# A graph network's first stage: the copies of transposed x, the second bias and a store change engines

## The chip, the cores and the metric

The kernel runs on one core of a Trainium2 chip. The metric is the device time of one execution in microseconds (us). Before the change the median of three runs is 1718.7 us.

## What is computed

50000 nodes with 128 features each, 18750 edges sorted by destination, all in fp32. The reference, cut to what matters:

```
def spline_conv(x, src, dst, u, W, root, bias):
    h = einsum('nd,kdo->kno', x, W)                       # two products per node
    msg = (1 - u) * h[0][src] + u * h[1][src]             # one message per edge
    agg = segment_sum(msg, dst) / max(count(dst), 1)      # mean per destination
    return agg + x @ root + bias

x1 = spline_conv(x,  src, dst, u, W1, root1, b1)
x2 = spline_conv(x1, src, dst, u, W2, root2, b2)
y  = layernorm(x + x2)
out = layernorm(y + message_mlp_and_node_mlp(y, edge_attr, u_glob))
```

The kernel never forms x2 in one place. Its first stage computes x1 and z = x + x1 @ root2; its second stage adds to z the means of the second convolution's messages (and, somewhere, the bias b2), and normalises.

## The kernel before

**Three stages.** `first_phase` makes the first convolution's messages, x1 and z; `second_phase` makes the second convolution's messages, sums them onto z and normalises to y; `third_phase` does the two multilayer perceptrons. Each is one pass over 98 groups. In a step c every engine handles edge group g = c (256 edges) and node group n = c - LAG (512 nodes; LAG is 8 in the first stage), so that messages are stored some steps before the nodes that they go to. `run_steps` writes out the steps: 24 are unrolled, then a hardware loop runs 8 steps a round, then the last ones are unrolled. The last 8 steps of a stage have nodes and no edges.

**Order.** Each engine runs its own instruction list in the order written; engines meet at semaphores. Names such as s_xT count groups, and `wait_ge(s_xT, n.done(1))` waits until group n is counted.

**A step of the first stage, as each engine has it.** TensorE (`tensor`): transposes x of group n into PSUM bank 3 (L675), transposes the gathered rows of the edges (L310), forms the root product of group n-1 in three passes of split numbers (L277, of nodeT_hi and nodeT_lo) and adds the window sums (L694), forms the edge products of group g-1 (L320), transposes x1T of group n-2 (L704) and multiplies it by root2 into bank 7 (L708). ScalarE (`scalar`): scales half of the messages (L337), copies x1 out of bank 6 (L722), xT out of bank 3 (L727), the edges' rows (L329), adds b1 to x1T (L734), and issues the stores of x1 and z (L462). VectorE (`vector`): adds bank 7 and xT to z (L757), mixes the messages (L349), makes the one-hot matrix (L470), the low part of the windows (L542) and of xT (L766). GpSimd (`gpsimd`): issues two indirect gathers (L373), subtracts window starts (L662), copies the high part of the windows (L538) and of xT, nodeT_hi (L665). SyncE (`sync`): stores the messages (L383), loads x (L452) and three windows of messages (L430), each in a DMA of its own.

**Node order.** The nodes of a group lie in xT and x1T as (u j), u of 4 and j of 128; z is stored as (t j u). The function

```
def in_order(t):
    return t.rearrange("p t (j u) -> p u (t j)", u=U)
```

is the view that turns one into the other: read through it, neighbours of the inner index lie 4 fp32 elements (16 bytes) apart. Before the change VectorE writes z through it, in the instruction that adds x.

**The bias b2.** In the second stage TensorE begins each group with a bf16 product of ones and b2_rows (L816), b2 in three bf16 parts, and then adds the transposed z (L819) and the window sums (L823). The parts are made once by VectorE in `weights_low` (L1392 to L1403), which stands in the first stage's step 4.

Of the kernel before, what the change touches and what calls it, by code (L numbers as in the profile page):

```python
# [6 lines left out]
ALU = mybir.AluOpType  # L7
# [7 lines left out]
P = 128  # L15
D = 128
# [73 lines left out]
def build(nc, x, src, dst, edge_attr, edge_weight, W1, root1, b1, W2, root2, b2,  # L90
# [33 lines left out]
    with ctx:  # L124
# [93 lines left out]
        b2_bc = sb("b2_bc", [P, D])  # L218
        b2_part = sb("b2_part", [P, 3, D], BF16)
        b2_left = sb("b2_left", [P, 2, D])  # L220
        b2_rows = sb("b2_rows", [P, U, D], BF16)
        ones = sb("ones", [P, P], BF16)
# [327 lines left out]
        def sum_messages(table):  # L550
# [6 lines left out]
            def node_group(number, first):  # L557
                with nc.Block() as block:
                    @block.sync
                    def _(sp):  # L560
                        sp.dma_start(edges, table[0:P, 0:D]).then_inc(s_in, 16)
                        sp.dma_start(ends[:, 0:2], messages[0][0:P, DEST - 1:ROW]).then_inc(s_in, 16)
                        with sp.Fori(1, EDGE_TILES) as k:
                            at = sp.snap(k * P)
                            sp.wait_ge(s_mm_all, k)
                            sp.dma_start(edges, table[bass.ds(at, P), 0:D]).then_inc(s_in, 16)
                            sp.dma_start(ends[:, 0:2], messages[0][bass.ds(at, P), DEST - 1:ROW]).then_inc(s_in, 16)
                        sp.wait_ge(s_all, 1)
                        sp.dma_start(tile_nodes(table, first + SUMMED)[:, :, 0:D], total[:, :, 0:D]).then_inc(s_out, 16)
                        sp.wait_ge(s_out, 16)  # L570
# [49 lines left out]
        def first_phase():  # L620
# [4 lines left out]
            s_xT = sem("nodes1_xT_copied")  # L625
            s_hi = sem("nodes1_xT_high_ready")
# [12 lines left out]
            def sync(sp, edges, nodes):  # L639
                joined = edges and nodes  # L640
                def step(g, n):
                    e.store(sp, g.back(3))
                    load_nodes(sp, n.back(-3), x, four_nodes, s_x, s_T)
                    load_windows(sp, n.back(-2), messages[0], window1, s_win, s_ag, e.s_put if joined else None)
                run_steps(sp, LAG, 0, step, edges, nodes)
                if edges:
                    all_stored(sp, e.s_put, 4)

            def gpsimd(pool, edges, nodes):
                top = pool.to_reg(N - 1)  # L650

                def step(g, n):
                    if not g.static or g.back(-2).number >= EARLY:
                        e.gather(pool, g.back(-2), top)
                    elif edges and g.back(-2).number == EARLY - 1:
                        fetch_sources(pool, g.back(-3), e.s_idx, e.s_T)
                    if n.real():
                        if n.follows(2):
                            pool.wait_ge(s_ag, n.back(2).done(1))
                        pool.wait_ge(s_xT, n.done(1))  # L660
                        pool.wait_ge(s_win[n.slot(4)], n.landed(16 * windows(edges and nodes)[0], 4))
                        pool.tensor_tensor(rel_all[:, bass.ds(n.number * W, W)], window1[:, n.slot(4), 0:W, DEST],  # L662
                                           starts[:, bass.ds(n.number * W, W)], ALU.subtract)
                        high_windows(pool, n, window1, edges and nodes)
                        pool.tensor_copy(nodeT_hi[:, n.slot(2), :], xT[:, n.slot(4), :]).then_inc(s_hi, 1)  # L665
                run_steps(pool, LAG, 0, step, edges, nodes)

            def tensor(pe, edges, nodes):
                def step(g, n):
# [29 lines left out]
                    if n2.real():  # L699
                        pe.wait_ge(s_x1T, n2.done(1))  # L700
                        if n2.follows(1):
                            pe.wait_ge(s_x1, n2.back(1).done(1))
                        for u in range(U):
                            mm = pe.transpose(tiles(bank[6])[:, u, :], x1T[:, n2.slot(2), u * P:(u + 1) * P], ident[:, :])  # L704
                        mm.then_inc(s_T1, 1)
                        if n2.follows(1):
                            pe.wait_ge(s_z, n2.back(1).done(1))
                        pe.matmul(bank[7][:, :], r2[:, :], x1T[:, n2.slot(2), :], start=True, stop=True).then_inc(s_r2, 1)  # L708
                run_steps(pe, LAG, 2, step, edges, nodes)

            def scalar(act, edges, nodes):
                joined = edges and nodes
                def step(g, n):
# [9 lines left out]
                    if n.real():  # L723
                        if n.follows(4):
                            act.wait_ge(s_z, n.back(4).done(1))
                        act.wait_ge(s_T, n.done(1))
                        act.activation(xT[:, n.slot(4), :], bank[3][:, :], ACT.Copy).then_inc(s_xT, 1)  # L727
# [8 lines left out]
                    store_nodes(act, n.back(4), z_tab, four_nodes, z, s_z, s_pz, placed=True)  # L736
                run_steps(act, LAG, 4, step, edges, nodes)
                if nodes:
                    all_stored(act, s_px1, 4)
                    all_stored(act, s_pz, 4)  # L740

            def vector(dve, edges, nodes):
# [3 lines left out]
                def step(g, n):  # L746
# [6 lines left out]
                    if n3.real():  # L753
                        if n3.follows(4):
                            dve.wait_ge(s_pz[n3.slot(4)], n3.back(4).landed(16, 4))
                        dve.wait_ge(s_r2, n3.done(1))
                        dve.tensor_tensor(in_order(z[:, n3.slot(4), :, :]), tiles(bank[7]),  # L757
                                          xT[:, n3.slot(4), :].rearrange("p (u j) -> p u j", u=U), ALU.add).then_inc(s_z, 1)
                    e.mixed(dve, g.back(2), u_mean if joined else u_all)
                    if n.real():  # L760
                        iota, count = (node_iota_u, W) if joined else (tile_iota_u, U)

                        dve.wait_ge(s_hi, n.done(1))
                        make_onehot(dve, n, every_window(iota[:, :, :].rearrange("p u q -> p (u q)"), count), s_ag, onehot_r, joined)
                        low_windows(dve, n, window1, joined)
                        dve.tensor_tensor(nodeT_lo[:, n.slot(2), :], xT[:, n.slot(4), :], nodeT_hi[:, n.slot(2), :], ALU.subtract).then_inc(s_lo, 1)  # L766
# [7 lines left out]
        def second_phase(first):  # L774
# [29 lines left out]
            def tensor(pe, edges, nodes):  # L804
# [3 lines left out]
                def step(g, n):  # L808
                    e.transposes(pe, g)
                    if n.real():  # L810
# [5 lines left out]
                        pe.matmul(sums[:, :], ones[:, :], b2_rows[:, :, :].rearrange("p u f -> p (u f)"), start=True, stop=False)  # L816
                        pe.wait_ge(s_x[n.slot(4)], n.landed(16, 4))
                        for u in range(U):
                            pe.matmul(tiles(sums)[:, u, :], node_in[:, n.slot(8), u, :], ident[:, :], start=False, stop=False, is_transpose=True)  # L819
# [330 lines left out]
        s_b2 = sem("b2_step")  # L1150
# [3 lines left out]
        with nc.Block() as block:  # L1154
# [18 lines left out]
            def _(act):  # L1173
                act.wait_ge(s_src, 32)
                for t, w in ((w1[:, :, :], W1.rearrange("k d o -> d k o")), (r1[:, :], root1), (r2[:, :], root2),
# [94 lines left out]
            def _(dve):  # L1270
# [4 lines left out]
                dve.memset(ones[:, :], 1.0)  # L1275
                dve.memset(b2_rows[:, :, :], 0.0)
# [94 lines left out]
        def rows_of_y(dve):  # L1371

            every = slice(None), slice(None), slice(None)
            dve.tensor_scalar(src_row[every], src_all[every], FULL * NODES, FULL * NODES - FIRST_LAST, ALU.is_ge, ALU.mult).then_inc(s_b2, 1)
            dve.wait_ge(s_b2, 6)
            dve.tensor_tensor(src_row[every], src_row[every], src_all[every], ALU.add).then_inc(s_b2, 1)
            dve.wait_ge(s_b2, 7)
            dve.tensor_scalar(src_tile[every], src_row[every], 7, U - 1, ALU.logical_shift_right, ALU.bitwise_and).then_inc(s_b2, 1)
            dve.tensor_scalar(src_y[every], src_row[every], P - 1, 2, ALU.bitwise_and, ALU.logical_shift_left).then_inc(s_b2, 1)
            dve.wait_ge(s_b2, 9)  # L1380
            dve.tensor_tensor(src_y[every], src_y[every], src_tile[every], ALU.bitwise_or).then_inc(s_b2, 1)
            dve.tensor_scalar(src_row[every], src_row[every], -NODES, None, ALU.bitwise_and).then_inc(s_b2, 1)
            dve.wait_ge(s_b2, 11)
            dve.tensor_tensor(src_y[every], src_y[every], src_row[every], ALU.bitwise_or).then_inc(s_y_rows, 1)

        def weights_low(dve):
# [5 lines left out]
            dve.tensor_copy(b2_part[:, 0, :], b2_bc[:, :]).then_inc(s_b2, 1)  # L1392
            dve.wait_ge(s_b2, 1)
            dve.tensor_tensor(b2_left[:, 0, :], b2_bc[:, :], b2_part[:, 0, :], ALU.subtract).then_inc(s_b2, 1)
            dve.wait_ge(s_b2, 2)
            dve.tensor_copy(b2_part[:, 1, :], b2_left[:, 0, :]).then_inc(s_b2, 1)
            dve.wait_ge(s_b2, 3)
            dve.tensor_tensor(b2_left[:, 1, :], b2_left[:, 0, :], b2_part[:, 1, :], ALU.subtract).then_inc(s_b2, 1)
            dve.wait_ge(s_b2, 4)
            dve.tensor_copy(b2_part[:, 2, :], b2_left[:, 1, :]).then_inc(s_b2, 1)  # L1400
            dve.wait_ge(s_b2, 5)
            for k in range(3):
                dve.tensor_copy(b2_rows[32 * k:32 * k + 1, :, :], b2_part[32 * k:32 * k + 1, k, :].unsqueeze(1).to_broadcast([1, U, D]))  # L1403
# [87 lines left out]
```

## Time and profile before

| what | value |
|---|---|
| median of 3 runs (1716.4 to 1724.92) | 1718.7 us |
| the profiled execution: its time, its span | 1720.27 us, 1718.4 us |
| busy share: TensorE, VectorE, ScalarE, GpSimd | 92%, 70%, 60%, 62% |
| root2 products (first stage's node work), first and last start | 78.6 us, 486.0 us |
| window sums of the second stage, first and last start | 526.6 us, 845.7 us |
| third stage's first transposes | 852.2 us |
| mean DMA rate over the span | 193 GB/s |

The span goes from the first to the last instruction, and the execution's time lies 1.87 us above it. Engines are called PE (TensorE), PEld (its weight loads), DVE (VectorE), ACT (ScalarE), POOL (GpSimd) and SP (SyncE); a trailing q is the engine's DMA issue. L708 is line 708. A matmul row's duration includes the time that its last columns take through the array, so that following rows overlap; the distance between starts tells how long the engine was held. An fp32 matmul has two rows, one for each half of the weights.

### The profile page before, as it was taken

Reading aid. Unit: us, or ns where it says so; the run is one execution under the profiler, and the core shown is the slowest. Engines: PE = TensorE matmul, PEld = TensorE weight load, DVE = VectorE, ACT = ScalarE, POOL = GpSimd, SP = SyncE. Lnnn points to the kernel's source line nnn. Section 1 sums busy time; section 2 is a strip of 40 time slices with the busy share of each in tenths; the row PEclk is TensorE's granted clock in tenths of the full one; section 3 lists DMA queues with packets and bytes.
Section 4 is the critical chain, followed back from the end, with each engine's and each line's share of the span. In section 5 each row is a group of like instructions: output and inputs, shape, how many; then the busy total and the mean of one; then the engine's idle time right before and its main releaser. Section 6 shows DMA issues by size and latency. Waiting matters only on the chain. (4 is left out here: it accounts for less than half of the span.)

```text
span 1718.4 us, 43435 instructions
## 1 busy us (share of the span) xinstructions
PE 1583.7 (92%) x10776; PEld 1400.4 (81%) x10812; DVE 1203.2 (70%) x3790; ACT 1031.6 (60%) x2555; POOL 1070.5 (62%) x1502
## 2 busy tenths in 40 slices
PE   1799999999958999999579999999999999999996
PEld 1587777777737888888479999999999999999985
DVE  2677777777736988889546666666666666666665
ACT  0366666666535777777535666666666666666655
POOL 5588888888458888773086555555555555555421
PEclk9899999999988999999989999999999999999999
DMA  2599999999937999999654444444444444444431
GB/s 75 135 291 293 291 293 289 290 289 293 280 134 229 305 292 302 291 301 285 211 145 120 132 131 131 135 134 134 135 133 131 131 130 130 130 135 136 122 108 53
DMA packets 342698, 330.94 MB, mean 193 GB/s; under 512 B 41840, under 2 KB 257842, under 8 KB 342610
## 3 DMA queue, kind: packets, MB, share of 16 engines
q1 hardware_dynamic: 264034, 187.07, 37.6%
q10 hardware_dynamic: 59760, 104.30, 18.0%
q0 software_dynamic: 18816, 38.57, 8.7%
q8 instruction: 34, 0.56, 0.1%
q14 instruction: 54, 0.44, 0.1%
HBM read 188.31 MB, written 141.46 MB: 192 GB/s over the span
## 5 line engine op out<-in xcount | busy, mean ns | idle before, releaser
L946 POOL TENSOR_TENSOR node_in<-node_in,b2b_bc 128x512 f32<-128x512 f32 x98 | 127.6, 1302 | 343.2 <-PE banks L980 343.2
L373 POOL DMA_INDIRECT erows<-in_x_dram,src_now x196 | 236.3, 1205 | 47.7 <-issue 44.9
L373 POOL DMA_INDIRECT erows<-x_tab,src_now x196 | 215.1, 1098 | 51.9 <-issue 40.7
L513 ACT ACTIVATE std<-mv,eps 128x4 f32<-128x4 f32 x196 | 58.1, 296 | 292.6 <-DVE mv L504 266.3
L373 POOL DMA_INDIRECT erows<-y_tab,src_now x196 | 202.1, 1031 | 46.4 <-issue 40.7
L320 PE MATMUL banks<-w,rowsT 128*128 128x256 f32 x784 | 212.8, 396 | 4.8 <-DVE mess_rows L349 4.8
L337 ACT ACTIVATE part<-banks,omu_mean 128x128 f32<-128x128 f32 x392 | 122.6, 364 | 146.5 <-PE banks L320 137.8
L1106 DVE TENSOR_TENSOR aggT_lo<-banks,aggT_hi 128x512 fp32r<-128x512 f32 x98 | 67.8, 692 | 150.2 <-ACT aggT_hi L1063 150.2
L533 ACT ACTIVATE done<-val,nmr,rstd 128x128 f32<-128x128 f32 x392 | 160.9, 490 | 0.0
L320 PEld LDWEIGHTS banks<-w,rowsT 128*128 128x128 f32 x784 | 139.6, 199 | 16.6 <-issue 5.2
L349 DVE SCALAR_TENSOR_TENSOR mess_rows<-banks,u_mean,part 128x128 f32<-128x128 f32 x392 | 119.0, 346 | 47.7 <-ACT part L337 39.2
L1032 PE MATMUL banks<-w2b,node_hid 128*128 128x128 f32 x784 | 151.4, 275 | 1.0 <-DVE val L1102 1.0
L1033 PE MATMUL banks<-w2b,node_hid 128*128 128x128 f32 x784 | 151.7, 275 | 0.0
L533 ACT ACTIVATE done<-banks,nmr,rstd 128x128 f32<-128x128 f32 x392 | 148.0, 473 | 1.4 <-DVE nmr L523 1.2
L823 PE MATMUL banks<-window_rows,onehot 128*128 128x128 f32 x1176 | 148.6, 277 | 0.0
L823 PEld LDWEIGHTS banks<-window_rows,onehot 128*128 128x128 f32 x1176 | 140.3, 193 | 0.0
L470 DVE TENSOR_TENSOR onehot_r<-node_iota_u,rel_all 128x528 fp32r<-128x528 f32 x98 | 70.1, 715 | 97.9 <-POOL nodeT_hi L665 97.9
L1090 DVE TENSOR_TENSOR edgeT_lo<-banks,edgeT_hi 128x512 fp32r<-128x512 f32 x98 | 67.8, 692 | 95.0 <-ACT edgeT_hi L1046 95.0
L1032 PEld LDWEIGHTS banks<-w2b,node_hid 128*128 128x128 f32 x784 | 126.1, 191 | 9.9 <-ACT node_hid L1071 1.1
L1071 ACT ACTIVATE node_hid<-banks,c_col 128x512 f32<-128x512 f32 x196 | 123.3, 681 | 4.6 <-PE banks L277 4.6
L310 PE MATMUL banks<-ident,erows 128*128 128x128 f32 x392 | 78.6, 284 | 45.7 <-issue 23.6
L734 ACT ACTIVATE x1T<-banks,b_col 128x512 f32<-128x512 f32 x98 | 67.4, 688 | 86.6 <-PE banks L694 86.6
(193 smaller groups left out, 4900.1 us busy)
## 6 DMA issues: line engine op xcount, KB each, us to landing
window_rows<-messages SPq DMA_DIRECT2D x588, 64.0 KB, 2.0
node_in<-in_x_dram SPq DMA_DIRECT2D x98, 256.0 KB, 4.3
x_tab<-val ACTq DMA_DIRECT2D x98, 256.0 KB, 4.2
z_tab<-done ACTq DMA_DIRECT2D x98, 256.0 KB
node_in<-z_tab ACTq DMA_DIRECT2D x98, 256.0 KB
y_tab<-done ACTq DMA_DIRECT2D x98, 256.0 KB
node_in<-y_tab SPq DMA_DIRECT2D x98, 256.0 KB
out_dram<-done SPq DMA_DIRECT2D x98, 256.0 KB, 2.5
```

What stands on the lines that cost most here:

```text
L310: mm = pe.transpose(bank[0][:, v * P:(v + 1) * P], erows[:, g.slot(8), v, :], ident[:, :])
L320: mm = pe.matmul(both, rowsT[:, g.slot(2), v * P:(v + 1) * P], self.w[:, :, :].rearrange("p k o -> p (k o)"), start=True, stop=True)
L337: a = act.activation(part0[:, g.slot(2), v, :], bank[1 + g.slot(2)][:, v * 2 * D:v * 2 * D + D], ACT.Copy, scale=at_group(weights, g)[:, v ...
L349: d = dve.scalar_tensor_tensor(out=self.buffer[:, g.slot(4), v, 0:D], in0=bank[1 + g.slot(2)][:, v * 2 * D + D:(v + 1) * 2 * D], scalar=at ...
L373: pool.indirect_dma_start(erows[:, g.slot(8), v, :], None, table, IndirectOffsetOnAxis(ap=src_now[:, g.slot(8), v:v + 1], axis=0), bounds_ ...
L470: return dve.tensor_tensor(out[:, n.slot(2), 0:count * width].rearrange("p (t q) -> p t q", t=count), iota, rel.unsqueeze(2).to_broadcast( ...
L533: a = act.activation(done[:, k, t, :], self.values[k][:, t, :], ACT.Identity, bias=nmr[:, k, t:t + 1], scale=rstd[:, k, t:t + 1])
L823: mm = pe.matmul(tiles(sums)[:, u, :], onehot[:, n.slot(2), k * P:(k + 1) * P], window[:, n.slot(4), t, :], start=False, stop=((t, u, k) = ...
L946: pool.tensor_tensor(node_in[:, n.slot(8), :, :], node_in[:, n.slot(8), :, :], b2b_bc[:, :].unsqueeze(1).to_broadcast([P, U, D]), ALU.add) ...
L1032: pe.matmul(tiles(bank[7])[:, u, :], node_hid[:, n2.slot(2), 0, u * P:(u + 1) * P], w2b[:, 0, :], start=True, stop=False)
L1033: mm = pe.matmul(tiles(bank[7])[:, u, :], node_hid[:, n2.slot(2), 1, u * P:(u + 1) * P], w2b[:, 1, :], start=False, stop=True)
L1071: act.activation(node_hid[:, n1.slot(2), m, :], bank[5 + m][:, :], ACT.Relu, bias=c2_col[:, m:m + 1]).then_inc(s_hr, 1)
```

## The change

Five edits. ScalarE now makes both copies of the transposed x from bank 3, nodeT_hi and xT, after an added wait for the sums of group n-2; GpSimd no longer copies nodeT_hi nor waits for xT. VectorE waits for GpSimd's window copy before the one-hot matrix and for xT only before nodeT_lo. TensorE writes the root2 product through `in_order`, and VectorE's addition reads it contiguously, adds b2 (a column now, one feature to a partition) and reads xT with neighbours 128 elements apart. SyncE issues the store of z, after the windows of the same step. The bf16 product of the second stage, the three bf16 parts of b2 and their tiles go away; the first transposition of z starts the sums. (A line in the fallback for unsorted inputs changes too; it is not run here.)

```
@@ sync, first stage
                     load_windows(sp, n.back(-2), messages[0], window1, s_win, s_ag, e.s_put if joined else None)
-                run_steps(sp, LAG, 0, step, edges, nodes)
+                    store_nodes(sp, n.back(4), z_tab, four_nodes, z, s_z, s_pz, placed=True)
+                run_steps(sp, LAG, 4, step, edges, nodes)
...
+                if nodes:
+                    all_stored(sp, s_pz, 4)
@@ gpsimd, first stage
-                        pool.wait_ge(s_xT, n.done(1))
...
-                        high_windows(pool, n, window1, edges and nodes)
-                        pool.tensor_copy(nodeT_hi[:, n.slot(2), :], xT[:, n.slot(4), :]).then_inc(s_hi, 1)
+                        high_windows(pool, n, window1, edges and nodes).then_inc(s_wh, 1)
@@ tensor, first stage
-                        pe.matmul(bank[7][:, :], r2[:, :], x1T[:, n2.slot(2), :], start=True, stop=True).then_inc(s_r2, 1)
+                        pe.matmul(in_order(tiles(bank[7])), r2[:, :], x1T[:, n2.slot(2), :].rearrange("p (u j) -> p u j", u=U),
+                                  start=True, stop=True).then_inc(s_r2, 1)
@@ scalar, first stage
+                        if n.follows(2):
+                            act.wait_ge(s_ag, n.back(2).done(1))
...
                         act.wait_ge(s_T, n.done(1))
+                        act.activation(nodeT_hi[:, n.slot(2), :], bank[3][:, :], ACT.Copy)
                         act.activation(xT[:, n.slot(4), :], bank[3][:, :], ACT.Copy).then_inc(s_xT, 1)
...
-                    store_nodes(act, n.back(4), z_tab, four_nodes, z, s_z, s_pz, placed=True)
@@ vector, first stage
-                        dve.tensor_tensor(in_order(z[:, n3.slot(4), :, :]), tiles(bank[7]),
-                                          xT[:, n3.slot(4), :].rearrange("p (u j) -> p u j", u=U), ALU.add).then_inc(s_z, 1)
+                        dve.scalar_tensor_tensor(out=z[:, n3.slot(4), :, :].rearrange("p t (j u) -> p (t j) u", u=U),
+                                                 in0=bank[7][:, :].rearrange("p (j u) -> p j u", u=U), scalar=b2_col[:, :],
+                                                 in1=xT[:, n3.slot(4), :].rearrange("p (u j) -> p j u", u=U),
+                                                 op0=ALU.add, op1=ALU.add).then_inc(s_z, 1)
...
-                        dve.wait_ge(s_hi, n.done(1))
+                        dve.wait_ge(s_wh, n.done(1))
                         make_onehot(dve, n, ...)
                         low_windows(dve, n, window1, joined)
+                        dve.wait_ge(s_xT, n.done(1))
                         dve.tensor_tensor(nodeT_lo[:, n.slot(2), :], xT[:, n.slot(4), :], nodeT_hi[:, n.slot(2), :], ALU.subtract).then_inc(s_lo, 1)
@@ tensor, second stage
-                        pe.matmul(sums[:, :], ones[:, :], b2_rows[:, :, :].rearrange("p u f -> p (u f)"), start=True, stop=False)
...
-                            pe.matmul(tiles(sums)[:, u, :], node_in[:, n.slot(8), u, :], ident[:, :], start=False, stop=False, is_transpose=True)
+                            pe.matmul(tiles(sums)[:, u, :], node_in[:, n.slot(8), u, :], ident[:, :],
+                                      start=(u == 0), stop=False, is_transpose=True)
@@ start of the program and weights_low
-                             (b2_bc[:, :], b2.partition_broadcast(P)),
+                act.dma_start(b2_col[:, :], b2.rearrange("(m p) -> p m", p=P), allow_slow_non_contiguous=True).then_inc(s_w, 16)
-                dve.memset(ones[:, :], 1.0)
-                dve.memset(b2_rows[:, :, :], 0.0)
-            dve.tensor_copy(b2_part[:, 0, :], b2_bc[:, :]).then_inc(s_b2, 1)
...
-            for k in range(3):
-                dve.tensor_copy(b2_rows[32 * k:32 * k + 1, :, :], b2_part[32 * k:32 * k + 1, k, :].unsqueeze(1).to_broadcast([1, U, D]))
```

## Rows read from the trace of the kernel before

**Rows 1.** Windows: length, busy time (and instructions) by engine, clock, DMA share, GB/s
```profile
129.00:430.00 301.00, 300.39 (x1754) 238.03 (x1753) 230.59 (x492) 186.60 (x422) 265.90 (x421) 1.00 0.95 291
560.00:780.00 220.00, 206.21 (x1507) 187.58 (x1530) 196.30 (x867) 164.99 (x533) 179.15 (x208) 1.00 0.98 297
900.00:1600.00 700.00, 700.00 (x5155) 655.13 (x5154) 475.23 (x1480) 433.73 (x983) 381.33 (x502) 1.00 0.46 132
```

**Rows 2.** TensorE timeline of an early step: start us, us, line, operation
```profile
95.41 1.02 PE L708 MATMUL banks<-x1T,r 128*128 128x512 f32 x2
96.27 0.60 PE L675 MATMUL banks<-ident,node_in 128*128 128x128 f32 x4
...
96.84 0.48 PE L277 MATMUL banks<-nodeT_hi,r_hi 128*128 128x512 f32 x1
97.16 0.40 PE L277 MATMUL banks<-nodeT_hi,r_lo 128*128 128x512 f32 x1
97.40 0.40 PE L277 MATMUL banks<-nodeT_lo,r_hi 128*128 128x512 f32 x1
...
99.61 0.59 PE L708 MATMUL banks<-x1T,r 128*128 128x512 f32 x1
```

**Rows 3.** DMA queues and issues, 130 to 430 us
```profile
messages<-mess_rows SPq DMA_DIRECT2D x70, 129.0 KB, 3.3
```

**Rows 4.** TensorE timeline, a later step
```profile
197.34 1.02 PE L708 MATMUL banks<-x1T,r 128*128 128x512 f32 x2
...
198.86 0.50 PE L277 MATMUL banks<-nodeT_hi,r_hi 128*128 128x512 f32 x1
```

**Rows 5.** Waits, 130 to 430 us: us in total, times, longest
```profile
DVE onehot_r L470 <- POOL nodeT_hi L665: 70.4, 70, 1.8
...
PEld banks L277 <- DVE nodeT_lo L766: 2.4, 10, 0.8
```

**Rows 6.** GpSimd timeline, the same later step
```profile
197.16 1.49 POOL L373 DMA_INDIRECT erows<-in_x_dram,src_now  x1 [0.16 <-issue]
...
201.47 1.49 POOL L373 DMA_INDIRECT erows<-in_x_dram,src_now  x1 [0.16 <-issue]
```

**Rows 7.** TensorE timeline near the end of the first stage
```profile
474.58 0.50 PE L277 MATMUL banks<-nodeT_hi,r_hi 128*128 128x512 f32 x1 [0.38 <-DVE nodeT_lo L766]
...
478.10 0.50 PE L277 MATMUL banks<-nodeT_hi,r_hi 128*128 128x512 f32 x1 [0.19 <-DVE nodeT_lo L766]
```

**Rows 8.** Groups by line, 100 to 450 us: count, busy us, mean ns
```profile
L757 DVE TENSOR_TENSOR done<-banks,node_hid 128x512 f32<-128x512 f32 x82 | 88.7, 1082 | 0.2
...
L708 PE MATMUL banks<-x1T,r 128*128 128x512 f32 x164 | 84.0, 594 | 0.0
...
L665 POOL CAST nodeT_hi<-node_hid 128x512 fp32r<-128x512 f32 x82 | 49.8, 607 | 0.0
L727 ACT ACTIVATE node_hid<-banks 128x512 f32<-128x512 f32 x82 | 49.2, 600 | 23.7 <-PE banks L675 22.2 <-issue 1.4
```

**Rows 9.** ScalarE timeline, the same later step
```profile
200.56 0.69 ACT L734 ACTIVATE x1T<-banks,b_col 128x512 f32<-128x512 f32 x1 [0.79 <-PE banks L694]
...
201.17 0.40 ACTq L462 DMA_DIRECT2D z_tab<-done  x1
```

**Rows 10.** Waits of the SyncE queue, 130 to 430 us
```profile
SPq L383 <- DVE mess_rows L349: 28.8, 44, 1.4
```

**Rows 11.** Groups by line, TensorE, 560 to 760 us
```profile
L816 PE MATMUL banks<-b_rows,ones 128*128 128x512 bf16 x38 | 14.5, 382 | 7.2 <-DMA window_rows<-messages 5.5 <-DVE onehot L470 1.3
```

**Rows 12.** Timeline of the start, all engines, 53 to 67 us
```profile
53.89 0.40 DVE L1392 CAST b_part<-b_bc 128x128 bf16<-128x128 f32 x1
...
56.52 0.16 DVE L1405 TENSOR_TENSOR c_col<-banks,b2a_col 128x2 f32<-128x2 f32 x1
...
59.44 0.76 PE L320 MATMUL banks<-w,rowsT 128*128 128x256 f32 x1 [4.81 <-DVE mess_rows L349]
...
66.85 0.19 POOL L662 TENSOR_TENSOR rel_all<-window_rows,starts 128x3 f32<-128x3 f32 x1 [11.28 <-DMA window_rows<-messages]
```

More of the change, by code:

```diff
@@ L217, in build @@
         b1_col = sb("b1_col", [P, 1])
[L218 to L222, printed above, removed]
+        b2_col = sb("b2_col", [P, 1])
         one = sb("one", [1, 1])
@@ L568, in _ @@
                         sp.wait_ge(s_all, 1)
-                        sp.dma_start(tile_nodes(table, first + SUMMED)[:, :, 0:D], total[:, :, 0:D]).then_inc(s_out, 16)
+                        sp.dma_start(tile_nodes(table, first + SUMMED), total[:, :, 0:table.shape[1]]).then_inc(s_out, 16)
                         sp.wait_ge(s_out, 16)
@@ L624, in first_phase @@
             s_T = sem("nodes1_x_transposed")
-            s_xT = sem("nodes1_xT_copied")
-            s_hi = sem("nodes1_xT_high_ready")
+            s_xT = sem("nodes1_xT_and_high_copied")
+            s_wh = sem("nodes1_window_nodes_and_high_ready")
             s_lo = sem("nodes1_xT_low_windows_low_onehot_ready")
@@ L739, in scalar @@
                     all_stored(act, s_px1, 4)
-                    all_stored(act, s_pz, 4)
             def vector(dve, edges, nodes):
@@ L1149, in build @@
         s_sa = sem("sources_ready")
-        s_b2 = sem("b2_step")
+        s_yr = sem("rows_of_y_step")
         s_y_rows = sem("rows_of_y_ready")
@@ L1373, in rows_of_y @@
             every = slice(None), slice(None), slice(None)
[L1374 to L1383, printed above, removed]
+            dve.tensor_scalar(src_row[every], src_all[every], FULL * NODES, FULL * NODES - FIRST_LAST, ALU.is_ge, ALU.mult).then_inc(s_yr, 1)
+            dve.wait_ge(s_yr, 1)
+            dve.tensor_tensor(src_row[every], src_row[every], src_all[every], ALU.add).then_inc(s_yr, 1)
+            dve.wait_ge(s_yr, 2)
+            dve.tensor_scalar(src_tile[every], src_row[every], 7, U - 1, ALU.logical_shift_right, ALU.bitwise_and).then_inc(s_yr, 1)
+            dve.tensor_scalar(src_y[every], src_row[every], P - 1, 2, ALU.bitwise_and, ALU.logical_shift_left).then_inc(s_yr, 1)
+            dve.wait_ge(s_yr, 4)
+            dve.tensor_tensor(src_y[every], src_y[every], src_tile[every], ALU.bitwise_or).then_inc(s_yr, 1)
+            dve.tensor_scalar(src_row[every], src_row[every], -NODES, None, ALU.bitwise_and).then_inc(s_yr, 1)
+            dve.wait_ge(s_yr, 6)
             dve.tensor_tensor(src_y[every], src_y[every], src_row[every], ALU.bitwise_or).then_inc(s_y_rows, 1)
@@ L1391, in weights_low @@
             dve.tensor_tensor(w2a_lo[:, :, :], w2a[:, 0:2, :], w2a_hi[:, :, :], ALU.subtract)
-            dve.tensor_copy(b2_part[:, 0, :], b2_bc[:, :]).then_inc(s_b2, 1)
[L1393 to L1401, printed above, removed]
-            for k in range(3):
-                dve.tensor_copy(b2_rows[32 * k:32 * k + 1, :, :], b2_part[32 * k:32 * k + 1, k, :].unsqueeze(1).to_broadcast([1, U, D]))
             dve.wait_ge(s_pr, GLOB_PRODUCT)
```

## The prediction

> **What bounds the kernel now.** I read the windows first, to see which stages the change can reach. In the first stage (the first of [rows 1]) TensorE is busy throughout at its full clock (1.00, the 2.4 GHz level), the DMA engines stand at 0.95, GpSimd at 266 of 301 us; in the second stage the DMA engines are at 0.98; the third is TensorE's and no line of it changes. So the question is what a step of the first stage waits for, and a busy share near 1 does not answer it, since matmul rows overlap. The TensorE timeline does. An early step goes from 95.41 to 99.61 us, 4.20 us, with L277 starting 1.43 us after L708 [rows 2]. Later, 70 message stores in 300 us give 4.29 us a step [rows 3], and in such a step L277 starts 1.52 us after L708 [rows 4]. The work is the same, so TensorE can do a step in 4.20 us and loses 0.09 us in front of L277, the product that needs nodeT_hi and nodeT_lo. The waits name the chain: VectorE waits in every step for GpSimd's nodeT_hi, 70.4 us over 70 steps, and TensorE now and then visibly for nodeT_lo, 2.4 us [rows 5]; most of its loss is too short to be listed. GpSimd itself waits for nobody: from one first gather to the next it is issuing or working for 4.31 us, the 0.16 us in front of the gather being its own issue [rows 6]. The first stage is therefore paced by GpSimd, with TensorE 0.09 us behind it and the DMA engines close to full. After the last edges VectorE's nodeT_lo still ends too late, and TensorE waits 0.38 and 0.19 us at L277 in steps 3.52 us long [rows 7].
>
> **nodeT_hi leaves GpSimd.** It takes 607 ns there [rows 8]. GpSimd's step falls from 4.31 to about 3.70 us, below TensorE's 4.20, and the one-hot matrix need no longer wait for xT. TensorE is late next, at 4.20. The static steps run at that already; the hardware loop and the two steps after it cover 74 node steps: 74 x (4.29 - 4.20) = 6.4 us, with 4.29 taken as 300/70 = 4.286. In the 8 steps without edges I take the mean of the two waits shown, 8 x 0.29 = 2.3 us; more may hide in a step of 3.52 us that lost its edge products.
>
> **ScalarE takes it.** The nearest row is its copy of the same 128x512 tile from the same bank, 600 ns [rows 8]; bounds 0 and 0.60 us a step, 59 us over 98 steps if nothing covered it. The cover is the 0.79 us that ScalarE idles in front of x1T, waiting for the window sums [rows 9], right behind the copies of bank 3: xT and the edges' rows come 0.6 us later at most, and xT is read next by nodeT_lo, whose engine has the freed second in hand. So I take 0. The added wait for the sums of group n-2 was met a step earlier. The z store leaves ScalarE, 0.40 us of issue [rows 9].
>
> **VectorE.** The waits change places: the one-hot matrix waits for the windows, only nodeT_lo for xT. Behind it queue z, the mixing and, through the messages, SyncE. VectorE is busy 230.6 us of the window's 301 [rows 1], 3.3 us a step, and its idle 1.0 us is the wait that goes. The new addition has a strided input where the old had a strided output (1082 ns [rows 8]); with the same cost, or even 0.5 us more, it stays under 4.20. I take 0.
>
> **SyncE takes the store of z.** Its wait, for a sum that VectorE makes before the messages of the same step, holds up the next message store by nothing. The issue costs 0.40 us [rows 9], and SyncE's listed idle time is 28.8 us over 70 steps, 0.41 a step [rows 10]: just covered. On the queue 256 KB now lie directly ahead of each message store; at the stage's 291 GB/s [rows 1] that is 0.9 us, which makes its 3.3 us landing [rows 3] about 4.2, one step. SyncE waits for that landing before it loads windows. Windows are loaded two groups ahead, so one late landing costs nothing, but there is no room for many. I take 0, with +0.40 us a step as the other end.
>
> **The root2 product in node order.** Its two rows hold TensorE from 95.41 to 96.27, 0.86 us, 0.43 for 512 columns each [rows 2]. No row of the trace has a matmul that writes fp32 elements 16 bytes apart. Below: nothing, since neither columns nor passes change. A gain has no source. Above: the port halves its rate, +0.86 us a step; further out, it writes as slowly as VectorE's strided addition, 1.08 us for 512 columns [rows 8], so 2 x 1.08 - 0.86 = +1.30. I take 0: L277 hands over 512 accumulated columns in 0.24 us (97.16 to 97.40 [rows 2]), so the port bears nearly twice the rate that an L708 row asks, and a pattern that halves its rate would just be hidden. The Trainium skill ("Advanced Engine Details and Errata", section "PSUM Cachelines") speaks against this: PSUM lines hold two fp32 values, and any non-contiguous pattern is said to slow matmuls significantly. No run here shows it yet; by that rule the time would be that of the second rival.
>
> **b2.** The bf16 product goes from the second stage (38 of its records in 200 us, 382 ns each with the array's own time [rows 11]). The DMA engines there are at 0.98 [rows 1], so at most the missing 0.02 of about 320 us can come back, 6.4 us; at least 0. I take 2. At the start VectorE's chain of small operations from 53.89 to 56.52 us goes [rows 12]: 2.6 us. TensorE had waited 4.81 us for VectorE there, and GpSimd's first windows 11.28 us for messages that hang on the same chain, so all of it counts. The b2 column is one small load for another, under the first gathers. The two memsets lie in front of VectorE's wait for TensorE: 0.
>
> **The sum.** 6.4 + 2.3 + 2.0 + 2.6 = 13.3 us. The profiled execution would go from 1720.3 to 1707.0; it stood 1.6 above the median of the runs shown, which goes from 1718.7 to 1705.4. I say 1705.
>
> **Rivals.**
> (1) Queue or DMA sets the pace instead: SyncE's step, just covered, stays near 4.29 us. For it: a DMA share of 0.95 would have to rise to 0.95 x 4.29/4.20 = 0.97, and the SyncE sum has no slack. Against it: the early steps hold 4.20, and the second stage holds 0.98. Without the 6.4 us: 1712, within 0.5% of before. If the whole issue of 0.40 us came on top in some 90 steps: 1748.
> (2) The strided write holds TensorE up. It decides from about 0.14 us a step on, for then 98 steps eat the 13.3 us. A halved rate on both passes: 1705 + 98 x 0.86 = 1789; on one of them: 1747. For it: TensorE is the next pace setter, so that every lost nanosecond counts; against it: the port's rate above.
> (3) The change frees GpSimd, but ScalarE delivers xT too late for nodeT_lo, so that TensorE goes on losing its 0.09 us. For it: two copies in a row from bank 3. Against it: the one-hot matrix and the windows' low part, done before, leave VectorE only the subtraction. 1712 too.
>
> **How the numbers follow.** Forecast 0.53 (its own range 1698 to 1712); rivals 1 and 3 at 1712 together 0.15, the dear form of rival 1 0.04, rival 2 0.28. About 0.5%, 8.6 us, is what a measurement of this kernel can tell from no change: faster means under 1710.1. Faster 0.53, same 0.15, slower 0.32. The range goes from 1698 (second stage and tail give all that they can) to 1792, which takes in the halved write; the VectorE-like write at 1832 stays outside.
>
> **What would show it.** Right: L675 still 0.86 us after L708, L277 1.43 after it in every step, GpSimd waiting for window sums or windows between its gathers, steps of 4.20 us. Rival 2: the second L708 row and L675 later than 0.43 and 0.86 us. Rival 1: SyncE no longer waiting for VectorE, but for landings, and GpSimd for windows. The b2 part is right if TensorE's first L320 after the mixing starts near 56.8 us in place of 59.44. A strided write that costs anything makes the prediction wrong first.

## The result: faster by 1.4 per cent

The kernel after runs in 1698.41 us (median; 1697.02 to 1699.92) beside 1721.81 for the kernel before in the same comparison: ratio 0.986, 95% interval 0.9814 to 0.9905. The forecast's direction and its main reason hold, its size does not: 13.3 us were forecast, some 24 came. 1698.41 lies at the lower edge of the range; 0.986 of the 1718.7 us that the forecast started from is 1694.6, below it.

A second profile of each kernel was taken in the experiments, since one execution differs from the next by a few microseconds. The starts of four rows and the span mark the stretches (the rows are the first and the last of the root2 product, the second stage's first window sum and the third stage's first attr transposition):

| us | before | again | after | again | mean change of the stretch |
|---|---|---|---|---|---|
| first root2 row | 78.6 | 79.1 | 72.8 | 72.3 | start: -6.3 |
| last root2 row | 486.5 | 487.8 | 468.8 | 466.8 | first stage: -13.0 |
| first window sum, second stage | 526.6 | 526.9 | 505.8 | 504.5 | between: -2.3 |
| first transposition, third stage | 852.2 | 855.3 | 832.2 | 828.1 | second stage: -2.0 |
| span | 1718.4 | 1721.7 | 1695.3 | 1693.5 | third stage: -2.1 |

The windows of after, to be held against [rows 1] (the limits follow the stages):

```profile
129.00:430.00 301.00, 301.00 (x1798) 242.45 (x1797) 261.01 (x505) 227.60 (x504) 256.55 (x356) 1.00 0.98 299
540.00:760.00 220.00, 196.90 (x1436) 175.78 (x1435) 193.48 (x854) 163.32 (x527) 176.48 (x211) 1.00 0.96 294
880.00:1580.00 700.00, 700.00 (x5170) 658.34 (x5169) 476.21 (x1486) 436.73 (x990) 383.72 (x504) 1.00 0.47 132
```

In each line the busy times are those of TensorE, its weight loads, VectorE, ScalarE and GpSimd. In the first stage the 0.61 us that TensorE still lacked is gone, the DMA share rose from 0.95 to 0.98, and ScalarE is 41 us busier. The timeline of a later step of TensorE, the counterpart of [rows 4]:

```profile
198.45 1.02 PE L705 MATMUL banks<-x1T,r 128*128 128x512 f32 x2
199.31 0.60 PE L672 MATMUL banks<-ident,node_in 128*128 128x128 f32 x4
199.75 0.38 PE L306 MATMUL banks<-ident,erows 128*128 128x128 f32 x2
199.88 0.48 PE L273 MATMUL banks<-nodeT_hi,r_hi 128*128 128x512 f32 x1
...
202.64 0.59 PE L705 MATMUL banks<-x1T,r 128*128 128x512 f32 x1
```

The root2 product (now L705, strided) holds TensorE for 0.86 us, as in [rows 2]; the split product (L277, now L273) starts 1.43 us behind it and no longer 1.52; the step is 4.19 us. The waits of the stretch from 130 to 430 us, beside [rows 5]:

```profile
DVE done L756 <- PE banks L705: 38.4, 68, 0.9
...
ACT nodeT_hi L727 <- PE banks L672: 29.7, 61, 0.6
...
ACT x1T L735 <- PE banks L691: 13.9, 68, 0.3
...
POOL rel_all L660 <- DMA window_rows<-messages: 4.1, 5, 1.6
```

VectorE's 70.4 us for GpSimd are gone; it waits for TensorE's product instead. GpSimd waits for windows, but seldom (5 times in some 70 steps). TensorE's wait for nodeT_lo is no longer listed. ScalarE's 0.79 us in front of x1T [rows 9] have become 0.2 (13.9 over 68). Of the SyncE queue only this is left of [rows 10]:

```profile
SPq L423 <- DMA messages<-mess_rows: 0.5, 1, 0.5
```

SyncE never waits for VectorE's messages now: the z store and the shorter step used up its slack, and no more than that. Groups by line, 100 to 450 us, beside [rows 8]:

```profile
L756 DVE SCALAR_TENSOR_TENSOR done<-banks,b_col,node_hid 128x512 f32<-128x512 f32 x85 | 96.5, 1135 | 47.8 <-PE banks L705 46.2 <-issue 1.6
...
L705 PE MATMUL banks<-x1T,r 128*128 128x512 f32 x168 | 86.0, 594 | 0.0
...
L727 ACT ACTIVATE nodeT_hi<-banks 128x512 fp32r<-128x512 f32 x85 | 51.0, 600 | 43.2 <-PE banks L672 38.2 <-issue 5.1
```

The strided product's row is 594 ns as before, the addition with a third operand, its strided side moved from output to input, 53 ns dearer, ScalarE's copy 600 ns as costed. And in the steps without edges, the counterpart of [rows 7], TensorE no longer waits at the split product; most steps are 3.07 us where they were 3.52 to 3.72:

```profile
458.26 0.47 PE L273 MATMUL banks<-nodeT_hi,r_hi 128*128 128x512 f32 x1
...
461.33 0.47 PE L273 MATMUL banks<-nodeT_hi,r_hi 128*128 128x512 f32 x1
```

### The profile page after: what moved, and what is told of

Read it like the earlier page. It is cut to its first block and busy times, and to the rows that moved or that the text cites. A ratio compares the mean times of both kernels' runs of the same rounds, so it can differ in the third digit from the quotient of the medians.

```text
span 1695.3 us, 43404 instructions
## 1 busy us (share of the span) xinstructions
PE 1558.1 (92%) x10714; PEld 1382.9 (82%) x10714; DVE 1227.6 (72%) x3780; ACT 1081.0 (64%) x2653; POOL 1052.1 (62%) x1404
## 3 DMA queue, kind: packets, MB, share of 16 engines
q10 hardware_dynamic: 45648, 78.54, 13.3%
## 5 line engine op out<-in xcount | busy, mean ns | idle before, releaser
L369 POOL DMA_INDIRECT erows<-in_x_dram,src_now x196 | 220.5, 1125 | 48.8 <-issue 42.1
L756 DVE SCALAR_TENSOR_TENSOR done<-banks,b_col,node_hid 128x512 f32<-128x512 f32 x98 | 111.2, 1135 | 56.0 <-PE banks L705 54.4
L273 PE MATMUL banks<-edgeT_hi,w1a_hi 128*128 128x256 f32 x392 | 118.7, 303 | 0.6 <-ACT edge_hid L1060 0.6
```

What stands on the lines that cost most here:

```text
L273: mm = pe.matmul(h, w, xx, start=(first and k == 0), stop=(last and k == len(passes) - 1))
L369: pool.indirect_dma_start(erows[:, g.slot(8), v, :], None, table, IndirectOffsetOnAxis(ap=src_now[:, g.slot(8), v:v + 1], axis=0), bounds_ ...
L756: dve.scalar_tensor_tensor(out=z[:, n3.slot(4), :, :].rearrange("p t (j u) -> p (t j) u", u=U), in0=bank[7][:, :].rearrange("p (j u) -> p ...
```

## The experiments

Ratios are to the kernel before, run alongside, with 95% intervals; 0.001 is 1.7 us. "Joined step" is the distance of two root2 products where edges and nodes run together: 4.291 us on average in before, 4.187 in after (130 to 430 us of the first profiles; the second ones have 4.303 and 4.173).

**The change in its parts.** nodeT_hi by ScalarE, nothing else:

```
-  pool.tensor_copy(nodeT_hi[...], xT[...])
+  act.activation(nodeT_hi[...], bank[3][:, :], ACT.Copy)
```

> The kernel before with one part of the change: ScalarE makes nodeT_hi and xT, GpSimd neither copies nor waits for xT. Theory (GpSimd's own length sets the step, TensorE's floor is 4.19 us): joined steps of 4.19 us, tail steps near 3.1 us, first stage (first to last root2 product) 396 us instead of 407, about 12 us faster than before. Rival (the step also needs the z store or the bias off its engines): steps stay near 4.25 to 4.29 us, under 5 us faster.

Measured 1709.28 us, 0.9922 (0.9907 to 0.9937), 13.4 us. All joined steps 4.18 to 4.19, the last 8 steps 23.9 us together (27.7 before): the theory. The second bias alone (column in VectorE's addition, no bf16 product, no chain):

> The kernel before with b2 added to z by VectorE, without the bf16 product and the chain that makes its rows; z is still written through the node-order view by VectorE. Theory: steps stay at 4.29 us; the first root2 product comes 2.6 us earlier by the chain itself, or up to 4.5 us if a shorter wait also spares TensorE its low clock there; the second stage keeps its 320 us, since the DMA engines bound it. Together 3 to 5 us faster. Rival (the product was on the path of the second stage): that stage 3 to 6 us shorter, 6 to 10 us faster in all.

Measured 1710.08, 0.9925 (0.9912 to 0.9939), 12.9 us: more than the theory's 3 to 5 and the rival's 6 to 10. Joined steps 4.29. The z store on SyncE alone:

> The kernel before with only the store of z moved to SyncE. Theory: nothing moves, within 3 us of before, steps 4.29 us, message stores landing about 1 us later. Rival (ScalarE's issue slot was part of the pace): steps shorter, 4 us or more faster. Second rival (SyncE has no room): steps over 4.35 us, 6 us or more slower.

Measured 1718.83, 0.9984 (0.9971 to 0.9997), joined steps 4.29: a gain of 0.5 to 5 us, where the forecast had 0; its middle, 2.8, is inside the 3 us that the theory allowed. SyncE's waits for messages fell there from 28.8 to 17.0 us. The kernel after with the root2 product written contiguously (VectorE reads both inputs strided):

> The changed kernel with the root2 product written contiguously again; VectorE's addition then reads both of its inputs with neighbours 128 elements apart. Theory (the strided write costs TensorE nothing, VectorE has room): same time as the changed kernel, steps 4.19 us, L705 to the next transposition 0.86 us in both. Rival (the write costs something that is hidden or paid): TensorE's 0.86 us gets shorter, the step below 4.19 us, 2 us or more faster than the changed kernel.

Measured 1695.82, 0.9841 (0.9828 to 0.9855), joined steps 4.187, against 0.9862 (0.9838 to 0.9887) for the unchanged after measured later: the intervals overlap, the step is the same. The strided write costs the step nothing.

**GpSimd's length or the handover?**

```
   high_windows(pool, ...)
+  pool.tensor_copy(unused[...], two_tiles_iota[...]).then_inc(s_wh, 1)
```

> The kernel after, with GpSimd given back a copy of a 128x512 tile behind its windows' high part (from a constant into a tile that nobody reads); ScalarE still makes nodeT_hi and xT, VectorE's waits are those of after. Theory A (GpSimd's length paced the first stage, as forecast: its instructions from one first gather to the next were 4.31 us): the joined steps go back to about 4.29 us or somewhat more, since the windows' parts wait behind the copy, and 8 to 12 us of the whole are lost, 1706 to 1711. Rival B (what cost was the handover, VectorE's one-hot matrix waiting for a copy on another engine that itself waits for xT): GpSimd takes the copy in its slack, steps stay at 4.19, 1698 to 1700.

Measured 1707.50, 0.9901 (0.9875 to 0.9927): theory A. Joined steps are 4.287 us on average again. GpSimd's timeline of one step:

```profile
263.34 1.01 POOL L370 DMA_INDIRECT erows<-in_x_dram,src_now  x1 [0.30 <-issue]
264.37 0.21 POOL L661 TENSOR_TENSOR rel_all<-window_rows,starts 128x3 f32 x1
264.50 0.52 POOL L535 CAST window_hi<-window_rows 128x384 fp32r<-128x384 f32 x1
264.96 0.62 POOL L664 CAST unused<-two_tiles_iota 128x512 fp32r<-128x512 f32 x1
265.51 0.18 POOL L359 COPY src_now<-src_all 128x2 int32 x1
265.85 1.49 POOL L370 DMA_INDIRECT erows<-in_x_dram,src_now  x1 [0.16 <-POOL src_now L359]
267.64 1.00 POOL L370 DMA_INDIRECT erows<-in_x_dram,src_now  x1 [0.30 <-issue]
```

4.30 us from second gather to second gather with no wait for another engine: its own instructions set the pace, whatever the copy is for. The last 8 steps stayed at 23.9 us, though the copy runs there too. So two things were removed: GpSimd's length, which ruled the joined steps, and the handover xT, GpSimd, VectorE, which ruled the steps without edges.

**The parts of b2.** Without the bf16 product:

```
-  pe.matmul(sums[:, :], ones[:, :], b2_rows[...], start=True, stop=False)
```

> The kernel before without the bf16 product of ones and b2_rows ahead of each second-stage group (that product and its 512 columns go, the tiles and the chain that fills b2_rows stay; the output lacks the second bias). The forecast's term: 2.0 us faster. Theory of the profiles of after and of the bias alone, whose second stage was as long as before's (321.4 and 321.3 beside 320.6 us): that stage waits for the gathers and not for TensorE, so nothing, within 0.5 us.

Measured 1717.28, 0.9964 (0.9949 to 0.9979), 6.2 us (3.6 to 8.8): the second theory, that the gathers hide it, falls, and the forecast's 2.0 was too little. Without the chain (`b2_part`, `b2_left`, `b2_rows` not filled):

> The kernel before without VectorE's nine instructions that split b2 into b2_rows in the start (the tiles stay, the second-stage product reads zeros; the output lacks the second bias). The forecast's term: 2.6 us faster. Theory of the profiles of after and of the bias alone (first split product some 4 us earlier, and the TensorE work in front of it done at the lower clock): 3 to 5 us faster, with the first r2 product at 74 to 75 us in place of 78.6. If the bias alone's -12.8 us is a sum, this run, the product's and the shifted kernel's make it up together; if most of it lies elsewhere, their sum stays under 9.

Measured 1721.20, 0.9991 (0.9978 to 1.0003), 1.5 us (-0.5 to 3.8): the forecast's 2.6 lies inside the interval, most of 3 to 5 does not. Its profile shows where the gain went, here the issue of the first window loads, GpSimd's first instruction on them, and TensorE:

```profile
56.86 1.10 PE L320 MATMUL banks<-w,rowsT 128*128 128x256 f32 x4 [2.17 <-DVE mess_rows L349]
...
59.93 1.43 SPq L430 DMA_DIRECT2D window_rows<-messages  x3
...
65.23 0.20 POOL L662 TENSOR_TENSOR rel_all<-window_rows,starts 128x3 f32<-128x3 f32 x1 [8.81 <-DMA window_rows<-messages]
...
68.30 0.79 PE L277 MATMUL banks<-nodeT_hi,r_hi 128*128 128x512 f32 x1 [5.20 <-DVE nodeT_lo L766]
```

The same places in before, beside [rows 12]:

```profile
62.49 1.43 SPq L430 DMA_DIRECT2D window_rows<-messages  x3
...
69.92 0.79 PE L277 MATMUL banks<-nodeT_hi,r_hi 128*128 128x512 f32 x1 [3.44 <-DVE nodeT_lo L766]
```

In e8 the edge product starts 2.58 us earlier than in [rows 12] and the window loads are issued 2.56 earlier, but GpSimd has the windows only 1.62 earlier, 5.30 us after the issue in place of 4.36, and the first split product comes 1.62 earlier too. It runs at the low clock again. The first root2 product starts at 76.07 us, 2.5 earlier than in before. Why the loads took longer was not found.

**Where the tiles lie.** The third stage, which the change does not touch, takes 8.387 us a step in after, e2 and e4, and 8.42 in before, e1 and e3. With the b2 tiles gone, the tiles allocated behind them moved by 3552 bytes (512 + 768 + 1024 + 1024 + 256 taken out, 32 put in for b2_col), 32 bytes short of a multiple of 512. Unused tiles shift them without any other edit: `spare = sb("spare", [P, 8])` in before, and `[P, 120]` in after.

> The kernel before, with one unused tile of 32 bytes a partition after ones, and nothing else: every tile allocated behind it (edge rows, their transposes, node rows, node_hid, the aggregate) starts 32 bytes further on, at the same offset within 512 bytes as in the kernel after. Theory A (where in SBUF the operands start sets the pace of the 512-column products): the third stage's step falls from 8.42 to about 8.39 us, 86 steps of it are about 3 us, the whole is 2 to 5 us faster (1718 to 1721 beside 1722.9). Theory B (the shorter third-stage step of the kernels without the b2 tiles comes from work taken out, or is chance from one execution to the next): step 8.42, time unchanged within 1 us.

> The kernel after, with one unused tile of 480 bytes a partition behind b2_col: the tiles behind it start at the same offset within 512 bytes as in the kernel before. Theory A (offset): third-stage step back at 8.42 to 8.43 us, the whole 2 to 5 us slower than the kernel after, 1700 to 1703. Theory B (work taken out, or chance): step 8.39, 1698.

The step went to 8.387 and to 8.42: theory A in both. The times: 1720.68, 0.9991 (0.9975 to 1.0008), and 1704.94, 0.9895 (0.9873 to 0.9916). Next, weights and moving tiles moved apart, then together:

> The kernel after, with an unused tile of 32 bytes ahead of the weights and one of 480 behind b2_col: the weights start 32 bytes further on, the moving tiles stay at the same offset within 512 bytes as in after. Theory A (the start of the moving tiles alone sets the third stage's step): 8.39. Theory B (what counts is whether weights and moving tiles start at the same offset within 64 bytes, which they do in after and not in before): 8.42 or more.

> The kernel after, with an unused tile of 32 bytes ahead of the weights: weights and moving tiles all start 32 bytes further on, all at a multiple of 64. Theory A (it counts whether weights and moving tiles lie alike within 64 bytes): third-stage step 8.39. Theory B (both have to lie at an odd multiple of 32): 8.42 or more.

p3 8.42 (one run, 1699.05 us), p4 8.387 (one run, 1702.09): theory B for p3 and A for p4.

| kernels | weights, bytes mod 64 | moving tiles mod 64 | third-stage step |
|---|---|---|---|
| before, e1, e3, e7, e8, e9, p2 | 32 | 0 | 8.42 |
| after, e2, e4, e5, e6, p1 | 32 | 32 | 8.387 |
| p3 | 0 | 32 | 8.42 |
| p4 | 0 | 0 | 8.387 |

In the 8.387 kernels the moving tiles lie a multiple of 256 bytes behind the weights, in the 8.42 kernels 32 bytes less than a multiple of 512; no kernel tells whether 64 bytes or a larger length is what counts. The groups by line from 1000 to 1500 us show it in the 512-column rows, here one of before, then after, p3 and p4 (mean ns behind the comma):

```profile
L277 PE MATMUL banks<-nodeT_hi,w2a_lo 128*128 128x512 f32 x119 | 47.1, 396 | 0.0
```

```profile
L273 PE MATMUL banks<-nodeT_hi,w2a_lo 128*128 128x512 f32 x119 | 46.5, 391 | 0.0
```

```profile
L275 PE MATMUL banks<-nodeT_hi,w2a_lo 128*128 128x512 f32 x118 | 46.6, 395 | 0.0
```

```profile
L274 PE MATMUL banks<-nodeT_hi,w2a_lo 128*128 128x512 f32 x120 | 46.9, 391 | 0.0
```

What this is worth was measured once more on the bias part, with 480 spare bytes, beside the unchanged after:

> The kernel before with the bias part of the change alone (no bf16 product, no chain, the second bias in VectorE's addition), and an unused tile of 480 bytes a partition, so that the tiles behind it keep their offset within 512 bytes. Theory A (the places carry only the third stage's 86 steps of 0.035 us, 3 us): step 8.42, 9 to 11 us faster than before, 1712 to 1714. Theory B (the places carry the unexplained rest as well): 7 us faster or less, 1716 or more. Under both the joined steps stay at 4.29.

> The kernel after, unchanged, in the same call as the bias part with old places. Theory A: 1697 to 1700, ratio to before 0.985 to 0.987; the 6.5 us by which the kernel after with shifted tiles stood above it in two different calls are 3 us of third-stage steps and spread of the executions. Theory B (the places are worth more than the steps show): 6 us under that kernel's 1704.9 again, and as much between the two bias kernels.

e9 1715.69, 0.9958 (0.9941 to 0.9976), step 8.42; after 1697.59, 0.9862. The bias part in old places gains 7.2 us, as much as the product and the chain one by one (6.2 + 1.5); with p1's 1.5 these make 9.2 of the bias part's 12.9. New places add 5.7 us to it, 5.7 to the whole change (p2) and 1.5 to before (p1), each uncertain by 3 to 6 us; the 86 full steps explain 86 x 0.035 = 3.0 us. e9 lies at theory B's edge, p1 at the edge of A's: whether the places carry more than the steps show stays open.

**The old kernel again.**

> The kernel before, unchanged, for a second profile. In the first profile TensorE's first root2 product starts 34.2 us after the first useful row, in the kernels alone with the old start (high copy alone, z store alone, shifted, product away) 31.3 to 32.7. Theory A (the first profile's start was long by chance): 31 to 33 us here, so the old start is about 32.3 and the new one 28 to 28.6, a gain of about 4. Theory B: 34 again. Third-stage step 8.42, joined steps 4.29 under both.

1723.51 us in one run, 34.4 us from the first useful row to the first root2 product: theory B, the long start came again. (In p1, the same program with its tiles 32 bytes further on, it is 32.7.) Windows of the start of before show what it consists of (clock third from the end):

```profile
57.00:61.00 4.00, 1.56 (x4) 1.31 (x5) 2.85 (x13) 0.00 (x0) 0.00 (x0) 0.78 0.24 39
61.00:65.00 4.00, 4.00 (x21) 3.34 (x20) 1.37 (x6) 2.41 (x9) 0.00 (x0) 0.79 0.75 212
...
69.00:73.00 4.00, 3.08 (x10) 2.77 (x11) 2.18 (x7) 0.19 (x1) 3.51 (x7) 0.56 0.90 196
73.00:77.00 4.00, 4.00 (x17) 3.38 (x16) 1.74 (x5) 1.99 (x5) 2.72 (x5) 0.59 0.88 253
```

The same for after:

```profile
57.00:61.00 4.00, 3.86 (x13) 3.19 (x14) 1.34 (x7) 0.99 (x4) 0.00 (x0) 0.60 0.64 182
61.00:65.00 4.00, 3.31 (x21) 2.47 (x19) 2.31 (x7) 3.82 (x12) 1.53 (x4) 1.00 0.72 168
...
69.00:73.00 4.00, 2.91 (x18) 2.64 (x19) 2.73 (x8) 2.30 (x7) 3.51 (x6) 1.00 0.81 207
73.00:77.00 4.00, 4.00 (x26) 3.19 (x25) 3.76 (x9) 2.98 (x8) 3.51 (x6) 1.00 0.75 211
```

In before the granted clock falls towards the 1.2 GHz level twice, each time behind an idle stretch of TensorE (4.81 and 3.44 us); in after once (2.39).

**The write port by itself.** Two bf16 products of 512 columns were added ahead of the root2 product, one contiguous (L707), one 16 bytes apart (L708):

```
+  pe.matmul(bank[7][:, :], plain_w[:, :], plain_x[:, :], ...)
+  pe.matmul(in_order(tiles(bank[7])), plain_w[:, :], plain_x[...], ...)
```

> The kernel after, with two bf16 products of 512 columns (one pass each, constants) into the bank of the second root product, ahead of it in every node step of the first stage: one writes contiguously, the other with its elements 16 bytes apart, as the second root product does. Theory A (the write port is not what holds such a product, in one pass as little as in the two of fp32): the two take the same 0.22 to 0.29 us, a step grows by about 0.45 us. Rival B (a pattern that halves the port's rate was hidden only behind the two passes of fp32): the strided one takes some 0.2 us more than the contiguous one.

One run, 1760.42 us, joined steps 4.82. TensorE's timeline:

```profile
204.92 0.38 PE L707 MATMUL banks<-plain_x,plain_w 128*128 128x512 bf16 x1
205.13 0.59 PE L708 MATMUL banks<-plain_x,plain_w 128*128 128x512 bf16 x1
205.52 1.06 PE L709 MATMUL banks<-x1T,r 128*128 128x512 f32 x2
206.42 0.60 PE L674 MATMUL banks<-ident,node_in 128*128 128x128 f32 x4
```

0.21 us contiguous, 0.39 strided, from start to start (the weights for L709 were in by 205.32): rival B.

## Why the prediction was right in its direction and wrong in its size

**nodeT_hi off GpSimd: right, but too small, 11.2 us in place of 8.7.** GpSimd set the joined step (e5 puts it back), TensorE is next, and the L273 sign came out to the hundredth. 74 x (4.291 - 4.187) = 7.7 us where 6.4 were taken: the early step of 4.20 was not yet TensorE's own 4.187. In the tail 27.7 - 24.2 = 3.5 us against 2.3, since the listed waits showed only part of the delay; the forecast had said so. Its sign that GpSimd would wait between its gathers hardly came, because GpSimd's other instructions grew longer (last section).

**ScalarE, VectorE, SyncE at 0: right.** ScalarE's cover shrank from 0.79 to 0.2 us and still held; SyncE's listed slack of 28.8 us went to 17.0 with the store alone (e3), to nothing in after, and no further, for TensorE is busy throughout. The condition of rival 1, a DMA share near 0.97, came about, at 0.98, without holding the step at 4.29; rival 3 did not come, for nodeT_lo is in time.

**The root2 product at 0: right, though its reason fell short.** Only the order of the writes changed between e4 and after, and the step did not. The forecast said that a pattern at half the rate would just be hidden, but by its own row, 0.24 us for 512 columns, half the rate is 0.48 a row, 0.05 above the 0.43 of the fp32 product, or some 10 us over 98 steps. What e6 measured for such a bf16 product is 0.39, under 0.43. That it came out under and not over was luck. The rule of the Trainium skill ("Advanced Engine Details and Errata", section "PSUM Cachelines") holds for the bf16 product here (0.21 to 0.39 us), and not for the fp32 one, 0.86 us both ways.

**The start: the step that failed.** The forecast took 2.6 us for the chain and nothing for the rest of the start. The start is shorter by 5.8 us (by 6.3 over two profiles). In the timeline of after, beside [rows 12] and the rows of before under e8:

```profile
57.14 2.05 PE L316 MATMUL banks<-w,rowsT 128*128 128x256 f32 x4 [2.39 <-DVE mess_rows L345]
...
60.23 1.43 SPq L426 DMA_DIRECT2D window_rows<-messages  x3
...
63.31 0.20 POOL L660 TENSOR_TENSOR rel_all<-window_rows,starts 128x3 f32<-128x3 f32 x1 [7.48 <-DMA window_rows<-messages]
...
65.82 0.50 PE L273 MATMUL banks<-nodeT_hi,r_hi 128*128 128x512 f32 x1 [1.29 <-DVE nodeT_lo L767]
```

The chain itself is about as costed: the edge product is earlier by 2.3 us (56.8 was forecast), and so is the issue of the first window loads. Three things came on top. GpSimd has the windows 3.08 us after their issue and not 4.36, 1.3 us more; this goes with the whole b2 part (3.0 to 3.5 us in all kernels that have it, 4.1 to 4.5 in those that keep the chain, 5.3 in e8), and which piece of it does so was not shown. From there to the first split product the way is 0.6 us shorter, 2.51 for 3.07, because no copy stands behind the windows on GpSimd (3.07 also in e2 and e5, which have one there, 2.51 in e1); that makes 4.1 us (69.92 to 65.82). And from the split product to the first root2 product it is 7.0 us in place of 8.7, the clock having stayed up: that row took 0.79 us in before and 0.50 in after. This last part is not the change's alone: p1, e3 and e7, with the start's work as it was, have 0.50 there too, and p4, with the whole change, 0.80. From the first transposition to the first root2 product the kernels with the old start (before twice, p1, e3, e7) take 33.2 us on average, those with the new one (after twice, e4, p2, p3, p4) 28.4: 4.9 us, still nearly twice the 2.6. The forecast counted GpSimd's copy only where it repeats, and read neither the landing of the first windows nor the clock there.

**The second stage: mis-sized.** 2.0 us were taken out of 0 to 6.4; the product alone is worth 6.2 (3.6 to 8.8). In the two pairs of profiles that stretch shortens by 2.0 on average and scatters by about as much. All 17 profiles together tell more: from the last root2 row to the third stage's first transposition the six kernels with the product take 366.1 us on average, the eleven without it 362.0, some 4 us less, 1.7 of them between the stages. What the missing product speeds up there was not shown.

**"The third is TensorE's and no line of it changes": wrong.** No line changed, but its operands moved: 3.0 us by the steps, where the forecast had 0.

**The sum.** By the first pair of profiles: start 5.8, first stage 11.9, between the stages 3.1, second stage -0.8, third stage 3.1, the span's 23.1; the forecast had 2.6, 8.7, 0, 2.0 and 0. The three parts measured alone add up to 13.4 + 12.9 + 2.8 = 29.1 us, 5 more than the whole; their intervals allow that, and nothing here explains it further. The 3 us between the stages (1.4 in the second profiles) are in part the product's, by the 1.7 above. No version beat the kernel after beyond the intervals.

## What to carry to other kernels

Follow an instruction that leaves an engine through each stage on its own: a copy that sets the pace of a loop may also stand in the chain of the start (0.6 us here) and in the handover of the last steps (3.5 us). What a shortened chain gives is settled at the next waits behind it, which can return less or more than was cut, and a tile that goes moves all tiles behind it, so a profile of an untouched stage should be compared too. Before believing or dismissing the cost of a strided write, ask how fast the product delivers its elements.

## What the runs showed of the hardware that was not expected

- Five of the six 512-column split products of the third stage's node part took 389 to 393 ns a row where the moving tile started a multiple of 256 bytes behind the weights, and 395 or 396 where it started 32 bytes short of a multiple of 512, whichever of the two lay on a multiple of 64 (before, after, p1 to p4). The first of the six took 433 to 437 in all of them. Why was not found.
- A bf16 product that writes its elements 16 bytes apart held TensorE for 0.39 us in place of 0.21 (e6).
- GpSimd gained little idle time: without the copy its other instructions became longer. rel_all went from 205 ns to 467 on average, nodeT_lo on VectorE from 685 to 873. GpSimd's and VectorE's timelines of after where they met:

```profile
264.49 1.28 POOL L660 TENSOR_TENSOR rel_all<-window_rows,starts 128x3 f32 x1
```

```profile
263.96 0.69 DVE L466 TENSOR_TENSOR onehot_r<-node_iota_u,rel_all 128x528 fp32r<-128x528 f32 x1
264.57 0.55 DVE L538 TENSOR_TENSOR window_lo<-window_rows,window_hi 128x384 fp32r<-128x384 f32 x1
265.04 0.68 DVE L767 TENSOR_TENSOR nodeT_lo<-node_hid,nodeT_hi 128x512 fp32r<-128x512 f32 x1
```

The 3-column instruction ends with the last of VectorE's three, at 265.77 and 265.72 us. The Trainium skill ("SBUF — State Buffer", section "SBUF: two separate sides") says that a VectorE operation with two SBUF inputs and a GpSimd operation that reads SBUF exclude each other; these rows agree, and no run tested it.
